# A DRAM pitch that is no power of two for the row chunks and the x batches

**Profile.** How to read it: one execution, slowest core, us unless ns; L and a number is a source line. 1 busy time by engine, 2 the same in 40 slices (tenths; PEclk the granted TensorE clock), 3 DMA queues, 4 the chain that set the end, 5 groups by cost and what they waited for, 6 DMA issues and landing times.

```text
span 226.8 us, 2498 instructions; the slowest of 8 cores (224.7 to 226.8 us)
## 1 busy us (share of the span) xinstructions
PE 155.1 (68%) x688; PEld 73.1 (32%) x688; DVE 166.4 (73%) x344; ACT 66.1 (29%) x119; POOL 37.2 (16%) x23
## 2 busy tenths in 40 slices
PE   0027999999999999999799699899959600000000
PEld 0002444444444443444344244344348500000000
DVE  0379888877876685587876569747587777799785
ACT  0274446353562551515325053250040000000000
POOL 1012530330303313043032122303000000000000
PEclk9999999999999999999999999999979975555555
DMA  5999999999999999999999999999999999999981
GB/s 127 285 329 349 320 318 370 315 337 331 334 340 335 327 333 337 338 305 350 358 319 329 351 326 343 338 325 330 338 332 343 331 339 341 346 338 336 331 296 62
DMA packets 13327, 72.77 MB, mean 321 GB/s; under 512 B 1409, under 2 KB 2818, under 8 KB 9218
## 3 DMA queue, kind: packets, MB, share of 16 engines
q1 hardware_dynamic: 13168, 72.36, 95.5%
q10 hardware_dynamic: 146, 0.26, 0.5%
HBM read 71.57 MB, written 1.05 MB: 320 GB/s over the span
## 4 chain that ended last, share of the span: by engine, by line
DMA 70%; issue 12%; DVE 11%; ACT 4%; SPq 1%; DVEq 1%; ACTq 0%
DMA adj_ring<-rows 42%; DMA adj_ring<-cols 28%; ACT h_full L249 4%; DVE flags L353 3%; DVE veps L316 2%; DVE newt L324 1%; DVE mask L339 1%; SPq L201 1%; DVE x_own L378 1%; DVE mv L313 1%; DVE stats L306 1%; DVE rstd L329 0%; DVE newt L327 0%; SPq L208 0%; DVE shift L332 0%
## 5 line engine op out<-in xcount | busy, mean ns | idle before, releaser
L353 DVE TENSOR_SCALAR_CACHE_REDUCE flags<-adj_ring 128x1792 uint8<-128x1792 f32 (+7 forms) x36 | 64.8, 1810 | 15.7 <-DMA adj_ring<-cols 15.0
L448 PE MATMUL ps_z<-mask,h_hi 128*128 128x512 fp8e5 x256 | 67.4, 387 | 1.2 <-POOL h_lo L230 1.2
L448 PE MATMUL ps_z<-mask,h_lo 128*128 128x512 fp8e5 x256 | 67.0, 385 | 0.0
L339 DVE TENSOR_SCALAR mask<-adj_ring 128x2048 uint8<-128x2048 f32 x32 | 46.3, 1447 | 23.9 <-DMA adj_ring<-rows 23.8
L230 POOL TENSOR_TENSOR h_lo<-h_full,h_hi 128x1024 f16<-128x1024 f32 x16 | 36.4, 2276 | 117.3 <-ACT h_hi L260 117.3
L437 PE MATMUL ps_count<-mask,ones 128*128 128x512 fp8e5 x128 | 33.7, 386 | 19.8 <-DVE mask L339 19.8
L249 ACT ACTIVATE h_full<-x_ring,shift,rstd 128x256 f32<-128x256 f32 x56 | 29.1, 590 | 24.1 <-DVE shift L332 24.1
L448 PEld LDWEIGHTS ps_z<-mask,h_hi 128*128 128x128 f16 x256 | 25.2, 99 | 33.2 <-issue 4.3
L448 PEld LDWEIGHTS ps_z<-mask,h_lo 128*128 128x128 f16 x256 | 25.4, 99 | 31.5 <-issue 2.2
L437 PEld LDWEIGHTS ps_count<-mask,ones 128*128 128x128 f16 x128 | 12.3, 98 | 35.9 <-issue 22.2
L306 DVE BATCH_NORM_STATS2 stats<-x_ring 128x6 f32<-128x256 f32 x56 | 19.6, 413 | 0.0
(11 more groups left out here) (25 smaller groups left out, 41.5 us busy)
## 6 DMA issues: line engine op xcount, KB each, us to landing
adj_ring<-rows SPq DMA_DIRECT2D x32, 1024.0 KB, 21.5
adj_ring<-cols SPq DMA_DIRECT2D x29, 896.0 KB, 17.3
x_ring<-x SPq DMA_DIRECT2D x14, 512.0 KB, 17.2
x_own<-x SPq DMA_DIRECT2D x2, 512.0 KB, 7.2
adj_ring<-cols SPq DMA_DIRECT2D x1, 768.0 KB, 16.4
out<-x_own SPq DMA_DIRECT2D x1, 768.0 KB, 6.5
adj_ring<-cols SPq DMA_DIRECT2D x1, 608.0 KB, 15.3
adj_ring<-cols SPq DMA_DIRECT2D x1, 448.0 KB, 13.4
```

The lines of the kernel that those rows point to most:

```text
L339: nc.vector.tensor_scalar(mask[:, g:g + ROW_GROUPS, :].rearrange("p g r -> p (g r)"), adj_ring[:, n % SLOTS, 0:ROW_GROUPS * R], 0.0, float ...
L353: nc.vector.tensor_scalar(flags[:, i % 2, 0:length], adj_ring[:, n % SLOTS, 0:length], 0.0, None, ALU.not_equal, ALU.add, accum_out=deg_pa ...
L448: last = nc.tensor.matmul(ps_z[fh][ih][:, :], h_part[:, h_slot(g), fh * P:(fh + 1) * P], moving(g, ih), start=(g == 0 and h_part is h_hi), ...
```

**Old kernel.**

| what | value |
|---|---|
| median of 3 runs | 231.53 us (231.06, 231.53, 231.56) |
| the profiled execution, span of the slowest core | 226.8 us (cores 224.7 to 226.8 us) |
| busy: PE, DVE, ACT, POOL | 155.1, 166.4, 66.1, 37.2 us |
| moved by DMA | 72.77 MB in 13327 packets, mean 321 GB/s |
| queue of the loads (q1) | 13168 packets, 72.36 MB, 95.5% of 16 engines' span |

**Computes.**

```python
h = jnp.maximum(_layernorm(x, axis=-1), 0.0)
A = (adj != 0).astype(x.dtype)
hidden = h @ W + b
deg = jnp.sum(A, axis=0)
out = x + A @ hidden / deg[:, None]
```

**Change tried.** In DRAM a row chunk now begins 1 MB + 36 KB after the one before it, and an x batch 512 KB + 20 KB after the one before it. The gaps lie behind the data of each chunk or batch and are not read. Inside a chunk the 128 lines (8 KB each for rows, 4 KB each for x) still follow one another. The column tensor, the order of the loads, the SBUF side and all computation stay.

```diff
+ROW_PITCH = P * ROW_GROUPS * R + 9 * R
+X_PITCH = P * BATCH * F + 5 * R
...
-    x = nc.dram_tensor("x", [BATCHES, P, BATCH * F], FP32, kind="ExternalInput").ap()
-    rows = nc.dram_tensor("rows", [ROW_CHUNKS, P, ROW_GROUPS * R], FP32, kind="ExternalInput").ap()
+    x = nc.dram_tensor("x", [BATCHES, X_PITCH], FP32, kind="ExternalInput").ap()
+    rows = nc.dram_tensor("rows", [ROW_CHUNKS, ROW_PITCH], FP32, kind="ExternalInput").ap()
     cols = nc.dram_tensor("cols", [TILES, P, OTHERS], FP32, kind="ExternalInput").ap()
...
+        def rows_from(chunk):
+            return rows[chunk, 0:P * ROW_GROUPS * R].rearrange("(p r) -> p r", p=P)
+
+        def x_from(batch):
+            return x[batch, 0:P * BATCH * F].rearrange("(p g f) -> p g f", p=P, g=BATCH)
...
-                    sp.dma_start(x_at(batch), x[batch].rearrange("p (g f) -> p g f", g=BATCH))\
+                    sp.dma_start(x_at(batch), x_from(batch))\
                       .then_inc(x_loaded(batch)[0], 16)
...
-                    sp.dma_start(adj_ring[:, n % SLOTS, 0:ROW_GROUPS * R], rows[load[1]]).then_inc(s_adj[n % SLOTS], 16)
+                    sp.dma_start(adj_ring[:, n % SLOTS, 0:ROW_GROUPS * R], rows_from(load[1])).then_inc(s_adj[n % SLOTS], 16)
```

More of the change, by code:

```diff
@@ L482, in rolled @@
             return np.concatenate([a[first:], a[:first]])
-        x_c = rolled(x).reshape(BATCHES, BATCH, P, F).transpose(0, 2, 1, 3).reshape(BATCHES, P, BATCH * F)
-        rows_c = rolled(adj[first:end].T).reshape(ROW_CHUNKS, ROW_GROUPS, P, R).transpose(0, 2, 1, 3)\
-            .reshape(ROW_CHUNKS, P, ROW_GROUPS * R)
+        x_c = np.zeros((BATCHES, X_PITCH), np.float32)
+        x_c[:, :P * BATCH * F] = rolled(x).reshape(BATCHES, BATCH, P, F).transpose(0, 2, 1, 3).reshape(BATCHES, -1)
+        rows_c = np.zeros((ROW_CHUNKS, ROW_PITCH), np.float32)
+        rows_c[:, :P * ROW_GROUPS * R] = rolled(adj[first:end].T).reshape(ROW_CHUNKS, ROW_GROUPS, P, R)\
+            .transpose(0, 2, 1, 3).reshape(ROW_CHUNKS, -1)
         cols_c = rolled(adj[:, first:end])[R:].T.reshape(TILES, P, OTHERS)
```

**Forecast.** The prediction took transfers to bound the kernel wherever the change acts. From 231.5 us it took off 0 to 1.2 us, likeliest 0.1 us, giving 231.4 us, 8 times in 10 between 230.2 and 232.8 us.

**Outcome.** The edit hardly moved the run time (-0.41%).

The changed kernel took 230.66 us (median of 20 executions, 230.01 to 233.48), the kernel before 231.50 us (median of 20, 230.67 to 233.22) beside it. The ratio is 0.9959 with a 95% interval of 0.9944 to 0.9974, so the change saves about 0.95 us (0.0041 x 231.5), and between 0.6 and 1.3 us by the interval. The execution of 233.48 us was a slow one, 1.5% above the fastest of its kernel, and the ratio leaves it out.

A forecast was written before the change was run, and what follows sets the result against it.

The forecast's parts named there:

- likeliest case: Whole kernel: time within 0.2% of the kernel before, chance 0.49; likeliest 0.1 us less than 231.5 us.
- The transfers bound the kernel, and no byte, packet or wait goes: From 15 to 215 us DMA engines stay busy at 333 to 338 GB/s; the change moves only where loads begin.
- The slack that the prediction gave to all engines: From 15 to 215 us, PE, DVE and ACT were all said to have slack; no size given.
- A power-of-two pitch can cost at most 1.2 us: Row and x loads: 335 against 338 GB/s for column loads, about 1% of their 125 us.
- Likeliest less 0.1 us, since the share is already 1.00 on both sides: Row and x loads: gain of 0 to 1.2 us, more likely nothing as DMA engines are already always busy.
- Rival: 8 KB lines that straddle a boundary of 8 KB slow the touched loads from 336 to 329 GB/s, 234.2 us: Half the row chunks start at odd 4 KB multiples; row and x loads 125 to 127.7 us; slower by over 0.2%: 0.23.

**Why the prediction held in its range and missed its likeliest case.**

The main finding, outright: the gain of 0.4% does not need the new pitch. Larger tensors, with data that begin a little behind their start, brought all of it at the old pitch. With the pitch of before (1 MB and 512 KB), the larger tensor sizes of the change, and the data begun 36 KB (rows) and 20 KB (x) behind the tensor's start, the kernel took 230.41 us, 0.9950 of the time before (0.9929 to 0.9970), as good as the change itself (0.9959). With gaps but pitches of 2 MB and 1 MB it took 1.0017 (0.9994 to 1.0041). That the sizes and starts act by where whole tensors lie in DRAM is argued, not shown, and which tensor counts stays open.

Point by point:

- *The transfers bound the kernel, and no byte, packet or wait goes.* This held. After the change the same 13327 packets moved the same 72.77 MB, with the DMA engines' share at 0.99 or 1.00 in all stretches from 15 to 215 us, so whatever changed had to be the time that packets take. The slack that the prediction gave to all engines was thin for TensorE, which was busy for 43.41 of 45, 48.27 of 50 and 42.24 of 45 us in the stretches from 15 to 155 us before the change, all but 3 to 6% of the time.
- *A power-of-two pitch can cost at most 1.2 us.* The bound came from setting the stretches with row and x loads (335 GB/s) against those with only column loads (338 GB/s), whose lines are 28 KB apart. The measured gain, about 0.95 us, lies under it, but that is partly luck. The stretches of one core scatter by more than the 3 GB/s of the bound: the unchanged kernel, profiled once more, had 331, 330 and 334 GB/s with row and x loads and 326 and 329 GB/s with column loads, the other way round, and already the 333 GB/s of one stretch before would have made the bound 1.5% of 125 us, or 1.9 us. Nor did the comparison catch the cause: with the x batches alone padded the kernel took 230.33 us (0.9958, 0.9939 to 0.9977), though x is 8.4 of the 41.9 MB and by bytes would have brought a fifth. A comparison of stretches within one execution sees a difference between loads; it can't see what slows or speeds every stretch alike.
- *Likeliest less 0.1 us, since the share is already 1.00 on both sides.* This is the step that failed: the term was sized at 0.1 us and measured 0.95 us, so that the likeliest case, no measurable difference (0.49), did not come, and faster (0.28) did. A share of 1.00 says that packets are in flight all the time, not that they go at one rate. The same core of the same unchanged kernel had 338, 333 and 335 GB/s from 15 to 155 us in one execution and 331, 330 and 334 GB/s in another, at a share of 1.00 or 1.01 in both, and its 8 KB packets took 390.0 ns on average in the one and 395.5 ns in the other. In the second, 67% of the 8 KB packets took 320 ns or less, with a median of 309 ns, but a twentieth took 781 ns or more. So the share was no reason to put the term near nothing. Whether the change shortens this tail the packets do not show: in the changed kernel 69% took 320 ns or less and the mean was 389.1 ns, against 68% and 390.0 ns in the first execution of the unchanged one.
- *Rival: 8 KB lines that straddle a boundary of 8 KB slow the touched loads from 336 to 329 GB/s, 234.2 us.* It did not come. With the row chunks alone padded the kernel took 231.05 us (0.9982, 0.9955 to 1.0009), and its 8 KB packets took 393.9 ns, against 390.0 and 395.5 ns in two executions of the unchanged kernel. And with the data begun 36 KB behind the start of the rows' tensor, where every line of 8 KB begins at an odd multiple of 4 KB from that start and not only half of the chunks, it took 230.41 us.

If no 8 KB packet took longer than the median, 16 engines would move 16 x 8192 B / 309 ns = 424 GB/s, an estimate, against 326 to 338 GB/s in the stretches. The Trainium skill, page "HBM Reference", section "Specifications (TRN2)", states that two cores share the bandwidth of an HBM domain, about 358 GB/s for each with both streaming, while one alone reaches about 425 GB/s, where its 16 DMA engines are the limit. The 326 to 338 GB/s here, with all eight cores loading, lie 6 to 9% under the first figure, and the estimate from the median packet is near the second; that the other core of a pair causes the tail no run here shows, as all ran on eight cores.

The Trainium skill, page "DMA: Bandwidth & Descriptors", section "Latency and other measured facts", tells of copies whose rate falls as the rows of their partitions lie at larger powers of two: 207 GB/s at 512 KB apart, 164 at 2 MB, 103 at 4 and 8 MB, and 214 again with 4 KB of padding on the 4 MB. Here the lines of one load are 8 KB (rows) or 4 KB (x) apart before and after, and the change moved only the distance between loads. Doubling that distance to 2 MB and 1 MB gave 1.0017 (0.9994 to 1.0041), so no loss of that size shows at the level between loads in this kernel.

What stays open is which tensor's size or place counts. Moving x alone by 20 KB inside 16 MB gave 1.0005 (0.9982 to 1.0029), rows alone by 36 KB inside 64 MB 0.9995 (0.9974 to 1.0015), and all three tensors by 20 KB 0.9999 (0.9980 to 1.0019). So neither a small shift of one tensor nor one of all three brings the whole gain. By the ratios of the times the x tensor's size looks like the common factor: the padding makes it 8.31 MB instead of 8 MB, and the clear gains (0.9950 with the pitch of before and the data begun 36 and 20 KB later, 0.9958 with x alone padded, 0.9959 with the change) are all of kernels with that size. The mean of the eight cores' spans, which scatters less, does not bear this out: with the row chunks alone padded, and x as before, it was lower than the unchanged kernel's by 0.6 +- 0.2 us, and with the rows moved alone by 0.4 +- 0.2 us, against 0.8 us with x alone padded and 0.9 us with the pitch of before and the later start. So both tensors seem to take part, and their parts do not add up. That any of it acts through the addresses is argued, not shown, as the addresses that the tensors got are not in the profile.

The kernel with the sizes of the change, the pitch of before and no shift at all, the cleanest case, came out at 0.9989 (0.9964 to 1.0015), with a mean span 0.5 +- 0.2 us lower: the sizes alone seem to bring a part of the gain, and neither the pitch nor the shift can be ruled out as adding to it.

The packets do not explain the gain. The packets of 4 KB (x) took 205.5 ns in the changed kernel and 193.5 ns in the unchanged one profiled a second time, those of 8 KB 389.1 and 395.5 ns, which nearly cancel (+12.0 ns x 2048 / 16 = +1.5 us and -6.4 ns x 4110 / 16 = -1.6 us), and 5.5 of the 6.4 ns lie between two executions of the unchanged kernel. The packet means are of one execution each, on different chips.

**What to carry to other kernels.**

When a change of layout gains a fraction of a per cent, run the same tensor sizes with the old layout before crediting the layout: padding also changes the sizes of tensors, and can move them. In a kernel bound by transfers, a DMA share of 1.00 is no proof that the rate is at its limit; two executions of the unchanged kernel at that share moved 335 and 332 GB/s here, in the mean of the eight cores from 15 to 155 us. A mean packet time far above the median says that some packets wait, but no run here has won that time back. For differences under half a per cent use the mean of the cores' spans over many executions, and never the spans of two single profiled ones.

**What the runs showed of the hardware that was not expected.**

- Eleven profiled executions, two of the unchanged kernel and one of each other, with the same packets and the same share, fell into two groups by the time of a 4 KB load packet: 190.0 to 198.6 ns, and 204.6 to 205.5 ns. What the second group shares is an x tensor of 8.31 MB in place of 8 or 16 MB. Neither the pitch nor the start of the data inside the tensor decided it, and no kernel with the slower packets was slower than the unchanged one.
- Packets of 8 KB have a long tail: in the unchanged kernel, profiled once more, a median of 309 ns, a mean of 395.5 ns, and 12% over 600 ns, with eight cores loading at 331 or 332 GB/s each from 15 to 155 us.
- The profiled execution of the kernel before had a slowest span of 226.8 us, while the slowest core's span of the same kernel averaged 229.8 to 230.0 us in three later sets of executions. Which part of these 3 us the chip makes was not tried.
